# A two-layer graph attention stack with residual layer norm: roots as powers on GpSimd, squares from the row sum, single spans for batches 12 and 13, and re-sorted engine orders

### Which function is being tuned?

```python
h = x                                              # (64, 128, 384), two layers
for l in range(2):
    m_left, m_right = h @ W_left[l].T, h @ W_right[l].T
    u_left, u_right = h @ m_left.T / sqrt(H), h @ m_right.T / sqrt(H)
    u = u_left * (adj_tri + diag_mask) + u_right * adj_tri.T
    e = exp(u) * adj
    attention = e / (e.sum(-1, keepdims=True) + 1e-10)
    ctx = attention @ (h @ W_lin[l].T + b_lin[l])
    h = relu(layer_norm(ctx, ln_a[l], ln_b[l], eps=1e-3))   # std with ddof=1, eps beside the std
out = layernorm(x + h, eps=1e-5)                            # eps under the root
```

### Which lines change?

1. The roots of all spans are powers on GpSimd; `root_table`, ScalarE's `ln_root` and `out_root`, and VectorE's `out_scales` and `out_shifts` are gone. All `out_mean`, `out_variance`, `out_rstd` are on GpSimd.
2. `out_squares` no longer waits for the mean. It squares `sum - H * value`, so its sum is H^2 times the sum of centred squares, and `out_variance` divides by H^3.
3. Step 15 loses `out_statistics` (a pass of VectorE over the row); it takes `out_squares` and GpSimd's root as the others do.
4. Steps 12 and 13 are spans of their own, and their outputs are made by `pool_output` on GpSimd.
5. The store of 14 is issued by ScalarE's queue behind `output(14)`; 12 and 13 are stored together when GpSimd has made both.
6. The order lists of all engines are sorted anew, from the first steps on.

```diff
-SPANS = [(k, k + 2) for k in range(0, BATCHES - 2, 2)] + [(BATCHES - 2, BATCHES - 1), (BATCHES - 1, BATCHES)]
+PAIRED = 12
+SPANS = [(k, k + 2) for k in range(0, PAIRED, 2)] + [(k, k + 1) for k in range(PAIRED, BATCHES)]
 def u_bank_of(k):
-    return k // 2 % 2 if k < BATCHES - 2 else k - (BATCHES - 2)
+    return k // 2 % 2 if k < PAIRED else k % 2
...
# sync: stores
-            for g, b in ((0, 0), (0, 2), (1, 0)):
-                sp.wait_ge(result_done, g * G + b + 2)
-                sp.dma_start(out[g, :, b:b + 2], residual[g][:, b:b + 2]).then_inc(stored, DMA)
-            sp.wait_ge(result_done, LAYER1 - 1)
-            sp.dma_start(out[1, :, 2], residual[1][:, 2]).then_inc(stored, DMA)
+            for b in (0, 2):
+                sp.wait_ge(result_done, b + 2)
+                sp.dma_start(out[0, :, b:b + 2], residual[0][:, b:b + 2]).then_inc(stored, DMA)
+            sp.wait_ge(pool_result_done, 2)
+            sp.dma_start(out[1, :, 0:2], residual[1][:, 0:2]).then_inc(stored, DMA)
             sp.wait_ge(late_result_done, 1)
             sp.dma_start(out[1, :, 3], residual[1][:, 3]).then_inc(stored, DMA)
...
# tensor: the first steps and the last ones
             linear(1)
-            linear(3)
             linear(2)
             scores(0)
...
             project(1, 0)
+            linear(3)
             context(0)
...
             scores(14)
+            context(12)
             scores(15)
-            context(12)
             context(13)
...
# scalar
             def out_squares(k):
                 g, b = group(k), place_in_group(k)
-                act.wait_ge(mean_done, span_of(k) - FIRST_OUT_SPAN + 1)
-                nc.scalar.activation(z[g][:, b], residual[g][:, b], ACT.Square, bias=minus_mean[:, k:k + 1],
-                                     accum_out=out_square_sum[:, k:k + 1]).then_inc(out_squares_done, 1)
+                act.wait_ge(summed_done, k - LAYER1 + 1)
+                nc.scalar.activation(z[g][:, b], residual[g][:, b], ACT.Square, bias=out_sum[:, k:k + 1],
+                                     scale=-float(H), accum_out=out_square_sum[:, k:k + 1]).then_inc(out_squares_done, 1)
...
+            def store(k):
+                g, b = group(k), place_in_group(k)
+                act.wait_ge(result_done, G + 1)
+                nc.scalar.dma_start(out[g, :, b], residual[g][:, b]).then_inc(stored, DMA)
...
-            hlin_high(0)
-            second_x_high(0)
-            second_x_high(1)
-            second_x_high(2)
             m_high(0, 5)
+            second_x_high(0)
+            hlin_high(0)
+            second_x_high(1)
+            second_x_high(2)
...
-            root_table()
+            attention_high(8)
+            output(9)
+            attention_high(9)
             hlin_high(14)
-            attention_high(8)
             output(10)
-            output(11)
+            out_squares(12)
             hlin_high(15)
             squares(14)
-            ln_root(7)
-            out_squares(12)
+            squares(15)
+            output(11)
             out_squares(13)
-            squares(15)
-            ln_root(8)
             out_squares(14)
-            out_root(7)
-            output(12)
-            output(13)
+            out_squares(15)
             output(14)
-            out_root(8)
+            store(14)
...
# vector
             def late_output(k):
                 g, b = group(k), place_in_group(k)
-                dve.wait_ge(act_scale_done, span_of(k) - ACT_ROOTS + 1)
-                nc.vector.tensor_scalar(residual[g][:, b, :], residual[g][:, b, :], out_moments[:, 0:1],
-                                        out_scale[:, k:k + 1], ALU.subtract, ALU.mult)\
+                dve.wait_ge(mean_done, span_of(k) - FIRST_OUT_SPAN + 1)
+                dve.wait_ge(out_scale_done, span_of(k) - FIRST_OUT_SPAN + 1)
+                nc.vector.tensor_scalar(residual[g][:, b, :], residual[g][:, b, :], minus_mean[:, k:k + 1],
+                                        out_scale[:, k:k + 1], ALU.add, ALU.mult)\
                   .then_inc(late_result_done, 1)
...
             row_eps(14)
             gained(14)
-            ln_scales(7)
+            ln_scales(8)
+            gained(15)
+            row_eps(15)
             scale_offset(14)
+            ln_scales(9)
             relu_residual(14)
-            row_eps(15)
-            out_mean(7)
-            gained(15)
-            ln_scales(8)
             scale_offset(15)
-            out_scales(7)
             relu_residual(15)
-            out_shifts(7)
-            out_statistics(15)
-            out_scales(8)
             late_output(15)
...
# gpsimd
+            def pool_output(k):
+                g, b = group(k), place_in_group(k)
+                pool.wait_ge(out_shift_done, span_of(k) - FIRST_OUT_SPAN + 1)
+                nc.gpsimd.tensor_scalar(residual[g][:, b], residual[g][:, b], out_scale[:, k:k + 1],
+                                        out_shift[:, k:k + 1], ALU.mult, ALU.add).then_inc(pool_result_done, 1)
...
             out_variance(6)
+            out_mean(6)
             out_rstd(6)
+            ln_root(8)
             out_shifts(6)
+            pool_output(12)
+            out_mean(7)
+            ln_root(9)
+            out_variance(7)
+            out_rstd(7)
+            out_shifts(7)
+            pool_output(13)
+            out_mean(8)
+            out_variance(8)
+            out_mean(9)
+            out_rstd(8)
+            out_variance(9)
+            out_shifts(8)
+            out_rstd(9)
```

More of the change, by code:

```diff
@@ L512, in _ @@
             project(1, 0)
+            linear(3)
             context(0)
+            project(1, 1)
             context(1)
-            project(1, 1)
             linear(4)
             project(1, 2)
+            context(2)
             project(1, 3)
-            context(2)
+            project(1, 4)
             context(3)
-            project(1, 4)
             project(1, 5)
             linear(5)
+            scores(4)
             transpose(0, 0)
-            scores(4)
             transpose(0, 1)
+            transpose(0, 2)
             scores(5)
             scores(6)
-            transpose(0, 2)
             scores(7)
+            linear(7)
             linear(6)
-            linear(7)
             project(2, 0)
             context(4)
+            context(5)
             project(2, 1)
-            context(5)
             project(2, 2)
@@ L541, in _ @@
             context(7)
+            linear(8)
             project(2, 5)
-            linear(8)
             linear(9)
@@ L547, in _ @@
             transpose(1, 0)
+            linear(10)
+            transpose(1, 1)
             scores(10)
-            transpose(1, 1)
-            linear(10)
             scores(11)
             transpose(1, 2)
-            linear(11)
             context(8)
             context(9)
+            linear(11)
             project(3, 0)
@@ L707, in _ @@
             m_high(0, 4)
+            m_high(0, 5)
+            second_x_high(0)
             hlin_high(0)
-            second_x_high(0)
             second_x_high(1)
             second_x_high(2)
-            m_high(0, 5)
+            exponent(0)
+            bias_high()
+            attention_high(0)
+            m_high(1, 0)
+            exponent(1)
             hlin_high(1)
             hlin_high(2)
-            exponent(0)
-            attention_high(0)
+            attention_high(1)
+            m_high(1, 1)
+            m_high(1, 2)
+            hlin_high(3)
             second_weights_high(LEFT)
[L718 to L725, removed]
             normalise(0)
+            second_linear_high(0)
             m_high(1, 3)
-            second_linear_high(0)
-            second_linear_high(1)
             normalise(1)
             m_high(1, 4)
+            m_high(1, 5)
             normalise(2)
+            second_linear_high(1)
             normalise(3)
-            m_high(1, 5)
+            second_weights_high(RIGHT)
             h_transposed(0, 0)
             h_transposed(0, 1)
+            hlin_high(4)
+            h_transposed(0, 2)
             exponent(2)
+            hlin_high(5)
             attention_high(2)
-            h_transposed(0, 2)
+            exponent(3)
             second_linear_high(2)
-            hlin_high(5)
             hlin_high(6)
@@ L744, in _ @@
             m_high(2, 1)
-            exponent(3)
+            attention_high(3)
             m_high(2, 2)
@@ L748, in _ @@
             m_high(2, 3)
-            attention_high(3)
             normalise(4)
             m_high(2, 4)
+            m_high(2, 5)
+            hlin_high(8)
             normalise(5)
-            m_high(2, 5)
-            bias_high()
             normalise(6)
             normalise(7)
-            hlin_high(8)
+            hlin_high(9)
+            exponent(4)
             h_transposed(1, 0)
-            exponent(4)
+            attention_high(4)
             h_transposed(1, 1)
-            hlin_high(9)
-            attention_high(4)
```

(197 more changed lines are left out.)

110 lines of the change are left out of this document (23 added, 87 removed), and 7 rows, old and new, of the table TILES.

### What does the profiler show before the change?

The page is one execution under the profiler, slowest core; times in us unless marked ns, Lnnn a source line. Parts: engine busy times, 40 slices in busy tenths (PEclk is TensorE's granted clock), DMA queues, the critical chain, the costliest instruction groups (busy, mean ns, idle before and its releaser), DMA issues.

```text
span 119.7 us, 1700 instructions; the slowest of 8 cores (118.6 to 119.7 us)
## 1 busy us (share of the span) xinstructions
PE 109.0 (91%) x596; PEld 97.6 (82%) x596; DVE 87.2 (73%) x223; ACT 65.5 (55%) x138; POOL 9.9 (8%) x28
## 2 busy tenths in 40 slices
PE   6989999999999999999999999999999999998200
PEld 6758888999888889999888889999888799997100
DVE  1529237899869676598799577448788996999982
ACT  4126074812954655945333835377626356889890
POOL 3000000000001120000002020000200204140410
PEclk9999999999999999999999999999999999999955
DMA  3999999994000000004307000000000000200306
GB/s 95 183 262 335 347 346 276 277 182 87 3 0 0 3 5 0 0 0 103 162 0 268 0 0 0 0 0 0 5 0 0 0 3 0 97 35 0 131 14 249
DMA packets 4183, 10.38 MB, mean 87 GB/s; under 512 B 592, under 2 KB 2128, under 8 KB 4176
## 3 DMA queue, kind: packets, MB, share of 16 engines
q1 hardware_dynamic: 4176, 10.29, 28.8%
HBM read 8.72 MB, written 1.57 MB: 86 GB/s over the span
## 4 chain that ended last, share of the span: by engine, by line
PE 77%; DVE 10%; DMA 5%; issue 2%; ACT 2%; SPq 1%; POOL 1%; DVEq 0%
PE tile L359 16%; PE tile L360 16%; PE tile L361 16%; PE c_bank L372 5%; DMA z<-w_feat_dram 5%; PE u_bank L361 4%; PE u_bank L359 4%; PE u_bank L360 4%; PE tile L372 3%; PE tile L496 2%; PE c_bank L480 2%; PE c_bank L478 2%; PE c_bank L485 2%; DVE residual L1010 2%; DVE z L1002 1%
## 5 line engine op out<-in xcount | busy, mean ns | idle before, releaser
L611 ACT ACTIVATE m_hi<-tile 128x512 fp32r<-128x512 f32 x21 | 12.3, 597 | 19.9 <-PE tile L361 15.9
L359 PE MATMUL tile<-ht_hi,w_hi 128*128 128x512 f32 x54 | 21.3, 394 | 0.0
L360 PE MATMUL tile<-ht_lo,w_hi 128*128 128x512 f32 x54 | 21.2, 393 | 0.0
L361 PE MATMUL tile<-ht_hi,w_lo 128*128 128x512 f32 x54 | 21.1, 391 | 0.0
L895 DVE TENSOR_TENSOR m_lo<-tile,m_hi 128x512 fp32r<-128x512 f32 x21 | 14.1, 682 | 5.4 <-ACT m_hi L611 5.4
L359 PE MATMUL tile<-w_hi,ht_hi 128*128 128x384 f32 x48 | 16.4, 341 | 0.0
L360 PE MATMUL tile<-w_lo,ht_hi 128*128 128x384 f32 x48 | 16.2, 337 | 0.0
L361 PE MATMUL tile<-w_hi,ht_lo 128*128 128x384 f32 x48 | 16.2, 337 | 0.0
L359 PE MATMUL u_bank<-m_hi,ht_hi 128*128 128x256 f32 x48 | 13.8, 289 | 0.0
L361 PE MATMUL u_bank<-m_hi,ht_lo 128*128 128x256 f32 x48 | 13.5, 282 | 0.0
L360 PE MATMUL u_bank<-m_lo,ht_hi 128*128 128x256 f32 x48 | 13.5, 282 | 0.0
(11 more groups left out here) (105 smaller groups left out, 215.7 us busy)
## 6 DMA issues: line engine op xcount, KB each, us to landing
residual<-x_tok_dram SPq DMA_DIRECT2D x2, 768.0 KB, 5.0
z<-w_feat_dram SPq DMA_DIRECT2D x6, 192.0 KB, 6.2
residual<-w_feat_dram SPq DMA_DIRECT2D x2, 576.0 KB, 14.9
out_dram<-residual SPq DMA_DIRECT2D x3, 384.0 KB, 2.4
adj<-adj_pair_dram SPq DMA_DIRECT2D x2, 512.0 KB, 11.8
x_in<-x_feat_dram SPq DMA_DIRECT2D x3, 256.0 KB, 6.2
x_in<-x_feat_dram SPq DMA_DIRECT2D x1, 768.0 KB, 11.5
hlin<-w_feat_dram SPq DMA_DIRECT2D x1, 576.0 KB, 9.0
```

Source lines behind the costliest of these rows:

```text
L359: nc.tensor.matmul(dst, lhs_hi, rhs_hi, start=first, stop=False)
L360: nc.tensor.matmul(dst, lhs_hi, rhs_lo, start=False, stop=False)
L361: return nc.tensor.matmul(dst, lhs_lo, rhs_hi, start=False, stop=last)
L611: nc.scalar.activation(m_hi[:, t % HC, t // HC, :], place(key)[:], ACT.Copy)\
```

### How fast was the old version?

| | |
|---|---|
| time, median of 3 (range) | 122.39 us (121.59 to 123.02) |
| the profiled execution: its own time, its span | 121.75 us, 119.7 us |
| spans of the 8 cores | 118.6 to 119.7 us |
| granted TensorE clock, mean of the core shown | 0.975 |
| busy: TensorE, VectorE, ScalarE, GpSimd | 109.0, 87.2, 65.5, 9.9 us |
| chain that ended last, by engine | PE 77%, DVE 10%, DMA 5%, issue 2%, ACT 2% |

### What was expected?

TensorE was taken to bound the kernel up to about 110 us, then the tail behind the last context. 122.4 + 0.5 (longer path) + 0.5 (GpSimd's queue) - 0.5 (body) = 122.9 us, 8 times in 10 between 121.2 and 124.3.

### Faster or slower?

The edit cost 2.3% of the run time.

The changed kernel takes 125.04 us (124.44 to 125.35) against 122.12 us, the median of four executions of the kernel before: a ratio of 1.0226, 95% interval 1.0149 to 1.0302. It is slower, by some 2.8 us: the interval lies wholly above 1, though not wholly above 1.02. The profiled execution of the changed kernel has a span of 123.1 us on its slowest core, and 121.7 to 123.1 us over the eight.

What follows compares the result with a forecast made beforehand.

Steps and rivals of the forecast that it cites:

- The longer path of the last row costs 0.5 us: Tail, step 15's output norm: squares, variance and power, about 1.8 us, replace statistics and short root, 1.33 us: 0.5 us more.
- GpSimd's queue ends 0.5 us after what the data needs: Tail: GpSimd's serial queue, pool outputs at 0.8 us each, runs about 113.3 to 117.9 us, ending some 0.5 us late.
- The re-sorted lists win 0.5 us in the body: Up to about 110 us, where TensorE bounds: the newly sorted order lists gain 0 to 0.5 us; the sum took 0.5.
- The 1.2 us wait: TensorE's list of waits: 1.2 us, placed before the first scores, one of two waits worth naming in the body.
- Single spans let VectorE start on 12 a microsecond earlier, which is eaten: VectorE, step 12: a microsecond's earlier start, eaten by added small operations and a moved `relu_residual`; no net gain summed.
- Slower, at 124.5 us, if the row passes take well over 1 us: GpSimd's pool outputs slow beside busy VectorE, both ahead of 15's root or scale: 124.5 us; slower by over 1%, chance 0.33.

### Why was the prediction wrong?

**The main cause.** In the stretch from the start of TensorE's last matmul to the end, which grew from 8.5 to 11.0 us, GpSimd has too much to do in its one queue. It makes the last roots, the means, the variances, the scales, and two outputs of whole rows; what the last row (step 15) needs stands behind all of it. With the two outputs moved to ScalarE and VectorE, which stood idle there, the stretch fell to 9.7 us and the ratio from 1.023 to 1.011. With the last two means moved to VectorE as well it fell to 9.0 us, and the ratio to 1.004. That is 2.0 of the 2.5 us. The other 0.5 us is the longer path: with only the last row's output norm moved to squares on ScalarE and a power on GpSimd, the kernel before went from 8.5 to 9.0 us, with a ratio of 1.0025 (0.9983 to 1.0068).

**"The longer path of the last row costs 0.5 us": right.** The statistics pass with ScalarE's short root was put at 1.33 us and its replacement at about 1.8 us. Alone in the kernel before, the replacement cost 0.47 us.

**"GpSimd's queue ends 0.5 us after what the data needs": the step that failed.** The mechanism was named, the size was four times too small: it was 2.0 us. The cost of a row pass was put at 0.8 us, and it was 0.66 and 0.83 us. What was mis-sized is the rest of the queue. It was put at 4.6 us from the first row output on (113.3 to 117.9), and it ran for 6.75 us (113.18 to 119.93). The count was short: between the root of row 15 and its scale, that power included, the list has eleven operations, and the prediction names six. Left out are the means and variances of 14 and 15 and the shift of 14, together 1.0 us in the trace without the gaps (the variance of 15 stands in the prediction's price of the longer path). The durations were short too. First, GpSimd's small operations are not always small. In the changed kernel a mean of one column takes 0.22 us at 117.58, when VectorE is idle, and 0.64 us at 113.80, when it starts 0.05 us behind a VectorE pass of 0.61 us that reads two tensors, and it ends 0.08 us behind the end of that pass. A power takes 0.55 to 0.57 us while VectorE is idle and 0.90 us beside it. The three operations that overlapped VectorE's passes after 113.7 us (0.64, 0.90 and 0.83 us against 0.22, 0.55 and 0.66) lost 0.9 us together. The Trainium skill's "GPSIMD Engine Reference", section "Specifications", says that GpSimd shares its SBUF interfaces with VectorE and contends with VectorE instructions that have two SBUF inputs. The trace agrees with it: the slow mean ran beside a pass that reads `z` and `offset` from there. Second, most operations of the queue start 0.08 to 0.14 us behind the end of the one before, needed or not, and fourteen run from 113.18 us on. Third, the waiting is paid twice: once for the root of row 15's layer norm (0.65 us of idle VectorE) and once for the scale of its output. A small part of the 2.0 us, 0.2 us, lies behind the last output, where the stores of 14 and 15 came 0.35 us apart and not 1.04; it was gone when the means had left the queue and the two stores came 0.75 us apart.

**"The re-sorted lists win 0.5 us in the body": wrong, they win nothing there.** The prediction gave 0 to 0.5 us of gain and took 0.5 into its sum. The 1.2 us wait which it placed ahead of the first scores is that of the warm-up matmuls for their memset, at the very start, and the changed kernel has it unchanged. It was taken for a wait of the scores, probably because the written tile is the score bank; the line number, and a start time, would have told. With the same lists of TensorE, VectorE and ScalarE and only the orders of GpSimd and of the stores changed, the last matmuls start at 110.44 us in the mean, against 110.47 in the kernel before. In the changed kernel itself they start at 111.18 us, and by the spans of its other executions (an estimate) some 0.4 us later than in the kernel before. On three of its cores VectorE waited 0.4 to 1.8 us for the last weights' transfer, which the new list asks for over a microsecond earlier. Moving that wait away made the time no better (ratio 1.026), and why the transfer landed later stays open.

**"Single spans let VectorE start on 12 a microsecond earlier, which is eaten": right as far as it goes.** VectorE's scale-and-offset pass for 12 starts 4.33 us ahead of the last matmul, against 3.37 us before. In the changed kernel the sum of row 15 comes 0.55 us later all the same (4.30 against 3.75 us behind the last matmul's start); with the outputs and the last means off GpSimd it comes 0.2 us earlier (3.56 us). So what ate the start was in good part the queue; the two causes that the prediction gave, small operations and a moved `relu_residual`, were not told apart.

**"Slower, at 124.5 us, if the row passes take well over 1 us": right in the place, wrong in the condition.** The passes took less than a microsecond, and the time came out beyond it all the same, at 125.04 us, since the small operations around them filled the queue.

**The rivals.** Was it the order of the queue rather than its length? With the last row's operations put ahead and one row output behind them, the last output came 0.4 us earlier, but the late row output then held a store, and the kernel was slower still (ratio 1.029, the stretch 12.05 us). So this order won a sixth of what the last output had lost, and other orders, with the store not held or the means behind the power, were not tried. Was it the single spans, the new lists or the store on ScalarE's queue? They are all in the kernel with the outputs and the last means off GpSimd, so together with the longer path they cost 0.4% (0 to 0.9%). How much of the 2.0 us is slowing beside VectorE and how much is plain length was not told apart by a run: 0.9 us is what the durations add up to.

### What carries over to other kernels?

At the end of a kernel, add up the queue of each engine from the last matmul on, with hand-overs, before adding work to the one that looks idle: GpSimd was busy 8% of the whole span before the change, and then had to carry fourteen operations in the last 7 us. Measure span less last matmul start on every core: it told 2.5 us from 0.1 us of scatter, where the whole span scattered by over 1 us. Cut that stretch again at the last output, to tell a late result from a late store. Before counting on a wait, look at when it happens.

### What was not expected of the hardware?

A GpSimd operation on a single column took three times as long (0.64 against 0.22 us) when it ran beside a VectorE pass that reads two tensors from SBUF, and ended 0.08 us behind it. The same mean took 0.52 us in the kernel with GpSimd's list in another order and 0.41 us in the one with the row outputs moved off GpSimd, and ended 0.09 us behind such a pass both times. A power beside a pass of VectorE that reads one tensor from PSUM and one from SBUF took 0.57 us (112.35 in the kernel with the row outputs moved), as it does with VectorE idle. A row pass of 128 x 384 on GpSimd took 0.66 to 1.03 us, by what VectorE did meanwhile; the same pass on VectorE took 0.47 us.
